# Pairwise dot products of a recommendation tower: two samples per matmul on halves of the array, and separate places for the last gathered rows

### What is the reference?

```python
e = jnp.stack([tbl_0[ids[:, 0]], ..., tbl_31[ids[:, 31]]], axis=1)   # 512 x 32 x 256
dots = jnp.einsum('bnd,bmd->bnm', e, e)
z = dots[:, iu, ju]                                                  # iu, ju: pairs i < j, 496
h = jnp.concatenate([z, dense_ctx], axis=1)                          # 512 x 512
h = jnp.maximum(h @ W_top1 + b_top1, 0.0)                            # 512
h = jnp.maximum(h @ W_top2 + b_top2, 0.0)                            # 256
y = h @ W_top3                                                       # 1
```

### Which lines change?

The last 32 gathers go to a buffer `late_rows` of 32 kB in each partition, which lies over `small_sb` and `high`, with a semaphore for each gather; the first of them waits until the whole look-up is done, and none waits for a transpose. The products take two samples together: 64 columns of `xt` by themselves on a half of the array, where the two 32x32 blocks on the diagonal are used. A bank holds one batch and not two, and the results are moved once a round, one batch at a time, and not once in two rounds.

```diff
+PAIR = 2
+PAIRS = GROUP // PAIR
+LATE = 32
+        with nc.sbuf_tensor("late_rows", [P, LATE, D], F32) as late_rows:
+            pass
         small_sb = sb("small_sb", [KR, TABLES, CHUNKS, D])
         high = sb("high", [KR, TABLES, CHUNKS, D], F32R)
...
-        dots_ps = [bank[:].rearrange("p (u g j) -> p u g j", u=UNIT, g=GROUPS) for bank in banks[2:4]]
+        dots_ps = [bank[:].rearrange("p (g j) -> p g j", g=GROUPS) for bank in banks[2:4]]
...
+        def place(i):
+
+            if is_late(i):
+                n = i - (NG - LATE)
+                return gathered[ROWS + n], 16, late_rows[:, n, :]
+            return gathered[i % ROWS], 16 * (i // ROWS + 1), rows[:, i % ROWS, :]
...
-        def moves(v, s, batches=range(UNIT)):
-
-            b, at = v // UNIT, v % UNIT * UNIT
-            first, number = batches[0], len(batches)
-            bank, u = dots_place(v * UNIT + first)
+        def moves(n, s):
+
+            b, at = divmod(n * SAMPLES, BLOCK)
             for q in range(QUADS):
 
                 skip = int(q == 0)
-                to = pairs[Q * q:Q * (q + 1), b % 2, skip:, (at + first) * SAMPLES:(at + first + number) * SAMPLES]
-                source = dots_ps[bank][Q * s:Q * (s + 1), u:u + number, :, q * JJ + skip:(q + 1) * JJ]
-                to = to.rearrange("i j (u m) -> i j u m", m=SAMPLES)[:, :, :, s * GROUPS:(s + 1) * GROUPS]
-                yield to, source.rearrange("i u g j -> i j u g")
+                to = pairs[Q * q:Q * (q + 1), b % 2, skip:, at + s * GROUPS:at + (s + 1) * GROUPS]
+                column = s % PAIR * Q + q * JJ
+                source = dots_ps[n % 2][Q * s:Q * (s + 1), :, column + skip:column + JJ]
+                yield to, source.rearrange("i g j -> i j g")
...
             for f in range(NF):
-                if fill_gathers(f)[-1] >= ROWS:
+                if NG - LATE in fill_gathers(f):
+
+                    pool.wait_ge(chunk_used, 2 * TWOS)
+                if fill_gathers(f)[-1] >= ROWS and not is_late(fill_gathers(f)[-1]):
...
             for r in range(ROUNDS):
-                if r in MOVES_IN:
-                    move(MOVES_IN[r], dve_quads(MOVES_IN[r]))
+                if r:
+                    move(r - 1)
...
-                    if n % UNIT == 0 and v >= 2 or n == NM - 1:
-
-                        unit = v - 2 if n < NM - 1 else v - 1
-                        pe.wait_ge(moved_act, unit + 1)
-                        pe.wait_ge(moved_dve, unit + 1)
-                bank, u = dots_place(n)
+                    if n >= 2:
+
+                        pe.wait_ge(moved_act, n - 1)
+                        pe.wait_ge(moved_dve, n - 1)
                 for g in groups:
                     for c in range(DC):
-                        for s in range(GROUP):
-                            x = xt[:, n % KEEP, c, g * GROUP + s, :]
-                            done = nc.tensor.matmul(dots_ps[bank][Q * s:Q * (s + 1), u, g, :], x, x,
+                        for p in range(PAIRS):
+                            at = g * GROUP + p * PAIR
+                            x = xt[:, n % KEEP, c, at:at + PAIR, :].rearrange("d s f -> d (s f)")
+                            quads = slice(p * PAIR * Q, (p + 1) * PAIR * Q)
+                            done = nc.tensor.matmul(dots_ps[n % 2][quads, g, :], x, x,
                                                     start=(c == 0), stop=(c == DC - 1))
```

More of the change, by code:

```diff
@@ L31 @@
 BATCHES = BLOCK // SAMPLES
-UNIT = 2
+PAIR = 2
+PAIRS = GROUP // PAIR
 JJ = N_FIELDS // QUADS
@@ L69 @@
 FOUND_BANKS = [(2, 3), (0, 1)] * 4
-MOVES_IN = {2: 0, 4: 1, 6: 2, 8: 3, 10: 4, 12: 5, 14: 6}
 def build_tower(nc, table, first_ids, ids, small_tables, small_ids, dense, w1, w2, b2, w3, out):
@@ L85, in build_tower @@
     assert DC == 2 and KR == P and N_FIELDS == Q and NM == 2 * HALF_BATCHES
+    assert LATE == 2 * TABLES * CHUNKS and (NG - LATE) % 2 == 0
     assert NF == EARLY + sum(FILLS_IN) and ROUNDS == NM - 1
@@ L155, in build_tower @@
         found_kept = sem("found_kept")
-        gathered = [sem(f"gathered{n}") for n in range(ROWS)]
+        gathered = [sem(f"gathered{n}") for n in range(ROWS + LATE)]
         transposed = sem("transposed")
@@ L198, in fill_gathers, with is_late @@
             return range(first, first + fills_of(n)[u])
+        def is_late(i):
+            return i >= NG - LATE
+        def place(i):
[3 more added lines that the diff above has]
+            return gathered[i % ROWS], 16 * (i // ROWS + 1), rows[:, i % ROWS, :]
         def by_dve(f):
@@ L239, in fills_in @@
             return range(EARLY + sum(FILLS_IN[:r]), EARLY + sum(FILLS_IN[:r + 1]))
-        def dots_place(n):
-            return (n // UNIT % 2, n % UNIT) if n < NM - 1 else (0, 0)
-        def moves(v, s, batches=range(UNIT)):
-            b, at = v // UNIT, v % UNIT * UNIT
-            first, number = batches[0], len(batches)
-            bank, u = dots_place(v * UNIT + first)
+        def moves(n, s):
+            b, at = divmod(n * SAMPLES, BLOCK)
             for q in range(QUADS):
                 skip = int(q == 0)
-                to = pairs[Q * q:Q * (q + 1), b % 2, skip:, (at + first) * SAMPLES:(at + first + number) * SAMPLES]
-                source = dots_ps[bank][Q * s:Q * (s + 1), u:u + number, :, q * JJ + skip:(q + 1) * JJ]
-                to = to.rearrange("i j (u m) -> i j u m", m=SAMPLES)[:, :, :, s * GROUPS:(s + 1) * GROUPS]
-                yield to, source.rearrange("i u g j -> i j u g")
+                to = pairs[Q * q:Q * (q + 1), b % 2, skip:, at + s * GROUPS:at + (s + 1) * GROUPS]
+                column = s % PAIR * Q + q * JJ
+                source = dots_ps[n % 2][Q * s:Q * (s + 1), :, column + skip:column + JJ]
+                yield to, source.rearrange("i g j -> i j g")
         def turned_parts(m):
@@ L261, in turned_parts, with dve_quads, act_quads @@
                     turn_ps[m].rearrange("p (k m) -> p k m", k=N1))
[L263 to L268, removed]
+        def dve_quads(n):
+            return range(3) if n < NM - 2 else LAST_QUADS[0]
+        def act_quads(n):
+            return range(len(dve_quads(n)), QUADS)
         block = ctx.enter_context(nc.Block())
@@ L328, in _ @@
                         pool.wait_ge(ids_ready, 2)
+                    landed, _, to = place(i)
                     nc.gpsimd.indirect_dma_start(
-                        rows[:, i % ROWS, :], None, table, bass.IndirectOffsetOnAxis(ap=row_ids[:, i:i + 1], axis=0)
-                    ).then_inc(gathered[i % ROWS], 16)
+                        to, None, table, bass.IndirectOffsetOnAxis(ap=row_ids[:, i:i + 1], axis=0)
+                    ).then_inc(landed, 16)
         @block.vector
@@ L368, in take_kept, with move @@
                     nc.vector.tensor_copy(*kept_parts(n)).then_inc(kept_dve, 1)
[L370 to L376, removed]
+            def move(n):
+                dve.wait_ge(dots_done, n + 1)
+                if n % BATCHES == 0 and n // BATCHES >= 2:
+                    dve.wait_ge(l1_done, N1 * (n // BATCHES - 1))
+                for s in dve_quads(n):
+                    for to, source in moves(n, s):
                         done = nc.vector.tensor_copy(to, source)
@@ L398, in _ @@
                     if f == NF - 2:
-                        move(NM // UNIT - 1, LAST_QUADS[0], range(1))
+                        move(NM - 2)
                         dve.wait_ge(biases_in, 32)
@@ L407, in _ @@
                     take_xt(f)
-            move(NM // UNIT - 1, LAST_QUADS[0], range(1, UNIT))
+            move(NM - 1)
             copy_flipped(2)
@@ L447, in take_kept, with move @@
                     nc.scalar.copy(*kept_parts(n)).then_inc(kept_act, 1)
[L449 to L455, removed]
+            def move(n):
+                act.wait_ge(dots_done, n + 1)
+                if n % BATCHES == 0 and n // BATCHES >= 2:
+                    act.wait_ge(l1_done, N1 * (n // BATCHES - 1))
+                for s in act_quads(n):
+                    for to, source in moves(n, s):
                         done = nc.scalar.copy(to, source)
@@ L493, in _ @@
             for r in range(ROUNDS):
-                if r in MOVES_IN:
-                    move(MOVES_IN[r], act_quads(MOVES_IN[r]))
+                if r:
+                    move(r - 1)
                 if r + KEPT_AHEAD < NM:
@@ L506, in _ @@
                     if f == NF - 2:
-                        move(NM // UNIT - 1, LAST_QUADS[1], range(1))
+                        move(NM - 2)
                         copy_flipped(0)
@@ L511, in _ @@
                     take_xt(f)
-            move(NM // UNIT - 1, LAST_QUADS[1], range(1, UNIT))
+            move(NM - 1)
             copy_flipped(3)
@@ L551, in fill @@
                 for t, i in enumerate(fill_gathers(f)):
-                    pe.wait_ge(gathered[i % ROWS], 16 * (i // ROWS + 1))
+                    landed, value, found = place(i)
+                    pe.wait_ge(landed, value)
                     for c in range(DC):
```

(9 more changed lines are left out.)

### Where does the old version spend its time?

The page is one execution under the profiler, slowest core; times in us unless marked ns, Lnnn a source line. Parts: engine busy times, 40 slices in busy tenths (PEclk is TensorE's granted clock), DMA queues, the critical chain, the costliest instruction groups (busy, mean ns, idle before and its releaser), DMA issues.

```text
span 162.6 us, 6854 instructions
## 1 busy us (share of the span) xinstructions
PE 146.9 (90%) x3062; PEld 129.1 (79%) x3062; DVE 81.7 (50%) x225; ACT 73.7 (45%) x163; POOL 106.2 (65%) x110
## 2 busy tenths in 40 slices
PE   6999999999988899198587999999999999998884
PEld 6788888888978797186476998889999799897673
DVE  0799957855699640019272370830916304553400
ACT  3447589384998655116060423731226304261421
POOL 1578777777787777777777777777777777700000
PEclk9999999999999999969789999999999999999999
DMA  3999978878799634667685333433343334310000
GB/s 112 316 339 359 322 221 238 229 213 268 218 287 290 221 93 133 197 193 250 211 241 176 112 97 111 121 105 101 111 114 114 100 109 116 107 36 4 4 4 1
DMA packets 12726, 26.80 MB, mean 165 GB/s; under 512 B 2901, under 2 KB 3609, under 8 KB 12698
## 3 DMA queue, kind: packets, MB, share of 16 engines
q0 software_dynamic: 4992, 13.64, 29.1%
q1 hardware_dynamic: 7562, 12.47, 23.6%
q10 hardware_dynamic: 144, 0.26, 0.6%
HBM read 26.36 MB, written 0.00 MB: 162 GB/s over the span
## 4 chain that ended last, share of the span: by engine, by line
PE 49%; POOL 25%; DMA 11%; issue 11%; DVE 1%; ACT 1%
POOL rows L329 25%; PE bank L592 14%; PE bank L585 13%; PE xt_ps L555 10%; DMA rows<-table,row_ids 8%; PE bank L619 4%; PE bank L645 3%; DMA first_sb<-first_ids 2%; PE bank L536 2%; PE xt_ps L645 1%; DVE pairs L377 1%; PE bank L653 1%; ACT h L472 0%; PE xt_ps L653 0%; ACT y L481 0%
## 5 line engine op out<-in xcount | busy, mean ns | idle before, releaser
L329 POOL DMA_INDIRECT rows<-table,row_ids x104 | 105.5, 1014 | 35.1 <-issue 28.6
L439 ACT COPY xt<-xt_ps 128x512 f32<-128x512 f32 (+1 forms) x45 | 23.5, 559 | 50.0 <-PE xt_ps L555 49.8
L555 PE MATMUL xt_ps<-ident,rows 128*128 128x128 f32 x208 | 30.9, 288 | 5.6 <-DMA rows<-table,row_ids 5.6
L585 PE MATMUL bank<-xt 128*32 128x32 f32 x2048 | 28.9, 204 | 4.8 <-issue 3.8
L585 PEld LDWEIGHTS bank<-xt 128*32 128x32 f32 x2048 | 24.0, 114 | 10.6 <-issue 5.7
L377 DVE COPY pairs<-bank 32x112 f32<-32x112 f32 (+3 forms) x100 | 26.9, 269 | 8.7 <-PE bank L585 7.5
L555 PEld LDWEIGHTS xt_ps<-ident,rows 128*128 128x128 f32 x208 | 23.8, 146 | 8.8 <-issue 5.3
L536 PE MATMUL bank<-one_hot,high 128*128 128x512 f32 (+1 forms) x128 | 28.9, 348 | 0.3 <-ACT high L426 0.3
L349 DVE TENSOR_SCALAR one_hot<-small_ids_sb,first_sb 128x512 fp32r<-128x512 int32 (+1 forms) x64 | 24.9, 425 | 8.1 <-PE bank L536 7.8
L536 PE MATMUL bank<-one_hot,low 128*128 128x512 f32 (+1 forms) x128 | 27.4, 336 | 0.0
L360 DVE COPY xt<-xt_ps 128x512 f32<-128x512 f32 (+1 forms) x12 | 7.8, 647 | 38.9 <-PE xt_ps L555 38.9
(11 more groups left out here) (34 smaller groups left out, 43.1 us busy)
## 6 DMA issues: line engine op xcount, KB each, us to landing
small_sb<-small_tables SPq DMA_DIRECT2D x32, 256.0 KB, 4.7
w_sb<-w SPq DMA_DIRECT2D x8, 256.0 KB
rows<-table,row_ids POOLq DMA_INDIRECT x104, 3.8
small_ids_sb<-small_ids SPq DMA_DIRECT2D x3, 256.0 KB, 6.9
small_ids_sb<-small_ids SPq DMA_DIRECT2D x4, 128.0 KB, 4.1
w_sb<-w SPq DMA_DIRECT2D x1, 512.0 KB, 5.1
small_ids_sb<-small_ids ACTq DMA_DIRECT2D x1, 256.0 KB, 3.8
ids_sb<-ids SPq DMA_DIRECT2D x1, 100.0 KB, 3.9
```

What stands on the lines that cost most here:

```text
L329: nc.gpsimd.indirect_dma_start(rows[:, i % ROWS, :], None, table, bass.IndirectOffsetOnAxis(ap=row_ids[:, i:i + 1], axis=0)).then_inc(gath ...
L439: nc.scalar.copy(*fill_parts(f)).then_inc(xt_act, 1)
L555: last = nc.tensor.transpose(xt_ps[f % 3][:, at:at + P], rows[:, i % ROWS, c * P:(c + 1) * P], ident[:])
L585: done = nc.tensor.matmul(dots_ps[bank][Q * s:Q * (s + 1), u, g, :], x, x, start=(c == 0), stop=(c == DC - 1))
```

### How fast was the old version?

| | before |
|---|---|
| median of three, us | 164.14 |
| the profiled execution's own time, us | 164.53 |
| its span, us | 162.6 |
| TensorE busy, us (share) | 146.9 (90%) |
| VectorE busy, us | 81.7 (50%) |
| ScalarE busy, us | 73.7 (45%) |
| GpSimd busy, us | 106.2 (65%) |
| products of pairs (line 585), instructions and busy us | 2048, 28.9 |
| a gather's median time from issue to landing, us | 3.8 |

### What happened to the run time?

The kernel now needs 2.5% more time.

With the change the kernel takes 167.85 us (median of ten; 166.85 to 169.48) against 163.63 us (median of ten; 162.63 to 165.66): a ratio of 1.0254, 95% interval 1.0212 to 1.0296. It is slower by 4.2 us. All ratios are of the undisturbed (fast) executions alone, those of the experiments to the kernel before on the same chip, so they can differ a little from the ratio of two medians.

The account below looks back on a forecast made before the run. The prediction took TensorE to bound the kernel where the change acts. To 164.1 us it added 1.7 us for dearer products and took off 1.2 us for issue gaps: 164.6 us, range 161.5 to 168.0.

Parts of the forecast that it names:

- the term for the products: Pair products on TensorE from about 80 us on: +2.4 ns for each of some 700 instructions, +1.7 us.
- 64 columns on halves ... should cost the same: Pair products on TensorE: same work as line 619's 128 columns on quarters, so 30.5 ns against 28.1 ns for two before.
- the slow tail: Pair products on TensorE: a half's 64-column weight load isn't hidden behind the other half's products, some 40 ns each, +8 us.
- The 1.2 us to be taken back from gaps laid to issue: Gaps of 1.93 and 1.15 us next to the products: half the instructions were to take back 1.2 us.
- free places for the last gathers take nothing off the path: Last 32 gathers on GpSimd: issued every 1.25 us without stopping, so free places were to gain nothing.
- the copies stay hidden: Result copies, twice as many and half as long: 2.6 us a round on VectorE, busy 8.35 of 19 us, so no cost.
- TensorE bounds the stage: Where the change acts: TensorE busy 18.78 of the 19 us from 88 us and 13.99 of the 14 before 149 us.

### Why was the prediction right in its range and direction and wrong in its size?

The prediction was 164.6 us, 0.5 us slower than before, within 161.5 to 168.0, with "within 1%" as the likeliest outcome. The measured 167.85 us lies inside the range by 0.15 us, but the kernel got 4.2 us slower, 2.5%, and a loss of over 1% had been given 0.31. That the time still fell inside owes something to luck: the term for the products was a third of what it measured.

**The main cause.** The loss of 4.2 us comes from the pair products on TensorE, not from the places, the copies or the banks: two samples cost 27.9 ns before and 35.0 ns after. With the products put back on quarters and everything else of the change kept, the kernel took 0.9993 times the time before (0.9926 to 1.0061). The instructions start in rounds over the parts of the array that are in turn. On quarters a round of four took 33 ns (median); on halves a round of two, which is the same work, took 58 ns. Two runs show the two sides of it. With the old 32-column products merely reordered so that two quarters are in turn and not four, the round stayed at 32 ns with half the instructions in it; two samples cost 35.2 ns and the kernel took 167.82 us, as slow as the change with no column more loaded or streamed. And with 64 weight columns on halves but only 32 columns streamed, the round still took 58 ns. So two parts in place of four pay only if a round gets no longer, and loading 64 weight columns made it longer.

**The step that failed: "64 columns on halves ... should cost the same", 30.5 ns, so +2.4 ns each and +1.7 us.** The row it was taken from (32 weight columns on four quarters, 128 columns streamed) has four parts in turn and small loads, so it could not show what a load of 64 columns costs. The halves have two in turn, and there the streaming isn't what is paid: with half the columns streamed an instruction still cost 34.8 ns. The price went with the weight columns, 17.6 ns for 32 and 34.8 ns for 64 at two parts in turn. The measured step is +7.1 ns by busy time, or +6.9 ns by the stretch of equal work that grew from 41.45 to 44.09 us. Over some 700 instructions that is +4.8 to +5.0 us.

That the round on halves waits for the loading of the weights is what these prices fit; it is inferred, as no record shows a load that blocks. Nor was it tried whether the products that add into one result one after another, as they do in all these kernels, set a part of the round. The prediction had named it as the slow tail ("a half's load of 64 weight columns isn't hidden", 40 ns each, +8 us), and 35.0 ns lies between its tail and its sum; the mechanism of the loss stood in the tail, not in the forecast. The Trainium skill, "TensorEngine Tiling (Array Packing)", Key Properties, says that tiles work independently and that weight loads and products of different tiles run in parallel. The trace agrees in direction: 12.8 to 13.9 ns with four tiles in turn, 17.6 ns with two. The skill's page "TensorE: Matmul & The Clock Gate", under LDWEIGHTS (loading the stationary operand), has the load time grow with the columns loaded, as P / 1.2 ns. By that rule 32 columns take 27 ns and 64 columns 53 ns, an estimate from the page's figure. The trace agrees: the rounds, in which each part gets one load and one product, took 32 to 33 ns and 58 ns, so 32 more weight columns made a round 25 to 26 ns longer. The 34.8 ns that an instruction cost on halves is less than one such load, as two halves share a round.

**Doubled streaming would not have been free either.** With 32-column loads on all four quarters and 64 columns streamed, two samples cost 34.6 ns and the kernel took 1.0259 times the time before. So two limits lie at nearly the same height (rounds of 58 and 56 ns), and either alone costs the whole loss; they do not add up. By these prices, mending one of them alone would not have rescued the change.

**The 1.2 us to be taken back from gaps laid to issue.** That halving the instructions removes these gaps held. The five kernels with 2048 product instructions have 3.8 to 8.3 us of them in front of the products; the two with 1024 have none. What it gained is another matter. In the kernel before, the gap of 1.93 us lay where TensorE has caught up with the gathers: without it TensorE came to a gather that hadn't landed and waited 2.9 us for it before 86.47 us, and round 5's layer 1 began at 87.13 us, against 85.44 us before. That gather took 6.0 us from its issue to its landing, against a median of 4.1 us, so a part of this delay belongs to the one execution. The gap of 1.15 us lay behind, after 86.97 us, where nothing but TensorE's own work was waited for, so it was time to be gained. In the profiled execution the half clock after that long wait took it back: two groups took 1.71 and 1.53 us in place of 0.89 and 1.08 us. What the other executions gained by it is not shown.

**What held.** That free places for the last gathers take nothing off the path: alone they gave a ratio of 1.0007 (0.9954 to 1.006). That the copies stay hidden: VectorE's busy time rose by 12.4 us, from 81.7 to 94.1, and the run on quarters with the same copies was as fast as before. (They are half as large but not half as long: 219 ns against 285 ns.) That TensorE bounds the stage: it is busy for 19.00 of 19.00 and 14.00 of 14.00 us after the change, so each nanosecond of a product there is paid.

**The sum as measured.** The two profiled executions are 5.8 us apart (spans 162.6 and 168.4 us), and this is where: round 5 begins 1.7 us later (85.44 and 87.13 us); from there to the first layer 3, 22.14 us became 23.82 us, 1.7 us more, with eight half-batches of products dearer, the gap of 1.15 us gone and the half clock come in; twelve half-batches further, 2.6 us more; and from the last batch's products to the end of the chain, 10.78 us became 10.59 us, as products of 2.09 in place of 1.30 us met a gap of 0.79 us that went. The medians are only 4.2 us apart. Twenty half-batches at 0.22 us would be 4.4 us by themselves (an estimate, by the price of the twelve); how the rest of the two profiles' difference falls out in an execution of median length is not shown.

### What carries over to other kernels?

When small products are packed into parts of the array, count three things for an instruction: its weight columns, its streamed columns, and how many parts are in turn; then find the row of your own trace that agrees in all three. Here a row that agrees in streamed work alone mispriced the change by a factor of three. The start times of single instructions show the rounds directly, where a mean price mixes them with the beginning of each group. Widening a product so that half its results are thrown away removes instructions but no weight columns; here it removed the gaps laid to issue and still lost 4.2 us. Before rewriting a packed loop, try its order: here the mere order of the same products was worth 3.4 us over twelve half-batches (40.43 against 43.84 us).

### What did the runs show of the hardware that had not been expected?

- The order of equal products over the quarters has a price: 12.8 ns an instruction with four quarters in turn, 17.6 ns with two. The round over the parts in turn lasted 33 and 32 ns, so it did not get shorter when half as many parts shared it.
- Gaps laid to issue stood in front of the products, between 64 and 91 us, in every kernel with 2048 product instructions (3.8 to 8.3 us together) and in none with 1024.
- On halves, 32 or 64 streamed columns cost the same, 34.8 and 35.0 ns.
- TensorE was busy for 12.00 of 12.00 us and was granted a clock of 0.50 throughout, from 76 to 88 us of the run whose halves streamed 32 columns; its clock over the span was 0.93 to 0.95 in all six executions. The half clock began at 68.0 us, after waits of 0.79 and 0.58 us for gathers, and ended at 91.9 us with TensorE as busy as before; 64 product instructions took 3.56 us in it and 1.99 us behind it. The other kernels' profiles have pieces at half clock too, but none so long. A busy TensorE by these records isn't always granted its 2.4 GHz. What exactly brought it about was not tried. The Trainium skill, "TensorE: Matmul & The Clock Gate", What's actually happening, puts the grant down to how busy the engine has been lately; the records of this stretch show it busy and at half clock all the same.
- On quarters the half-batches take either 0.69 us or some 0.9 us on the chain, in the kernel before as in the one that has the whole change but products on quarters; in the slower ones the rounds of four grow from 32 or 33 to some 50 ns midway; why was not settled. Between the products of these two (27.9 and 25.7 ns for two samples) lies such a difference, and it isn't one that the two kernels' times confirm.
